# The opening of a recommender tower in another order, and its triple products grouped by bank

## The diff under test

W2 is laid out transposed by the host and loaded in four parts straight into the buffer from which TensorE multiplies it, so TensorE's 26 transposes of it and ScalarE's seven copies go; W1 is loaded ahead of W2, and the bias that was loaded with W1 comes after the first part of W2. On VectorE the splits of the dense input and of the top weights, and then the sums for `wide1` (in two stages: the fields of groups A and B once 18 products are out, those of C once all 26 are), come ahead of tile 0's products; `wide2` comes behind them, then the split of the small tables, then tile 1's products. TensorE transposes `wide1` and the dense input, then runs tile 0 to its end, perceptron included; tile 1's triple products and contraction follow with four look-ups among them, and tile 1's perceptron falls into tile 2 as in the loop. In every tile, a bank's four products into `acc_first` now come together and are signalled, and then its four into `acc_second`; ScalarE copies each on its own signal.

```diff
-            sp.dma_start(w2_rows, w2).then_inc(w2_loaded, 16)
             sp.dma_start(w1_rows[:, :], w1.rearrange("i l m -> i (l m)")).then_inc(w1_loaded, 16)
-            sp.dma_start(pair_w[:, PAIRS:W], b1.rearrange("(p o) -> p o", o=1)).then_inc(w1_loaded, 16)
+            for n, (lo, hi) in enumerate(zip(W2_PARTS, W2_PARTS[1:])):
+                sp.dma_start(w2_t[:, lo:hi, :], w2[:, lo:hi, :]).then_inc(w2_loaded[n], 16)
+                if n == 0:
+                    sp.dma_start(pair_w[:, PAIRS:W], b1.rearrange("(p o) -> p o", o=1)).then_inc(b1_loaded, 16)
...
+            def make_wide1():
+                dve.wait_ge(ring_emptied, SUMS_FROM + C0)
+                settle()
+                add_wide1((
+                    (A0, NA, 0, FIELDS, [(B0, NB_, 0, FIELDS, B0, 1)]),
+                    (B0, NB_, ROW_B, WID_B, [(A0, NA, B0, 1, 0, FIELDS)]),
+                ))
+                dve.wait_ge(ring_emptied, SUMS_FROM + FIELDS)
+                step(nc.vector.tensor_copy(wide1[:, :, WITHIN], sums[:, :, PAIRS]))
+                add_wide1((
+                    (A0, NA, 0, FIELDS, [(C0, NC, 0, FIELDS, C0, 1)]),
+                    (B0, NB_, ROW_B, WID_B, [(C0, NC, ROW_B, WID_B, NB_, 1)]),
+                    (C0, NC, ROW_C, NC, [(A0, NA, C0, 1, 0, FIELDS), (B0, NB_, ROW_B + NB_, 1, 0, WID_B)]),
+                ))
+                dve.sem_inc(wide_ready, 1)
...
-            dve.wait_ge(ring_filled, SUMS_FROM)
-            set_ones(0)
+            split_dense()
+            split_top()
+            make_wide1()
             product_tile(0, 0, look=False)
-            make_weights()
-            split_top()
-            split_dense()
+            make_wide2()
+            split_small()
             product_tile(0, 1, look=False)
-            split_small()
             dve.wait_ge(row_of_ready, 1)
             find_rows(0, 0, 0, 0)
             add_parts(0, 0, 0, 0, 0)
...
-            pe.wait_ge(w2_loaded, 16)
-            for n, job in enumerate(w2_jobs):
-                bank = take_bank(W2_FROM + n)
-                for x, j in enumerate(job):
-                    ins = nc.tensor.transpose(bank[:, P * x:P * (x + 1)], w2_rows[:, :, j], identity[:, :])
-                ins.then_inc(ring_filled, 1)
...
+                wait_for(pe, triples_copied, i * (2 * BANKS_PER_BLOCK) + 2 * (n - 1) - 1)
+                for x in range(BANK_STEPS):
+                    t = BANK_STEPS * s + x
+                    ins = nc.tensor.matmul(
+                        acc_first[n % 2][0:FIRST, FIELDS1 * G * x:FIELDS1 * G * (x + 1)],
+                        pairs[half % 2][:, t, 0:FIRST],
+                        diag[half % 2][:, t, :, :].rearrange("p j g -> p (j g)"), start=True, stop=True)
+                ins.then_inc(triples_done, 1)
+
                 wait_for(pe, triples_copied, i * (2 * BANKS_PER_BLOCK) + 2 * (n - 1))
                 for x in range(BANK_STEPS):
                     t = BANK_STEPS * s + x
-                    nc.tensor.matmul(
-                        acc_first[n % 2][0:FIRST, FIELDS1 * G * x:FIELDS1 * G * (x + 1)],
-                        pairs[half % 2][:, t, 0:FIRST],
-                        diag[half % 2][:, t, :, :].rearrange("p j g -> p (j g)"), start=True, stop=True)
                     ins = nc.tensor.matmul(
                         acc_second[n % 2][0:SECOND, SECOND_FIELDS * G * x:SECOND_FIELDS * G * (x + 1)],
...
-            for n in range(BANKS_PER_TILE):
-                triple_banks(0, n)
-            weights_by_feature()
-            sum_triples(0, 0, 0, FIELDS)
+            def first_tile():
+                for n in range(BANKS_PER_TILE):
+                    triple_banks(0, n)
+                second_weights_by_feature()
+                sum_triples(0, 0, 0, FIELDS)
+                pe.wait_ge(ring_emptied, JOBS)
+                sum_cross(0, 0)
+                sum_pairs(0, 0)
+                pe.wait_ge(dense_w_loaded, 16 * STACK)
+                for r in range(RESULTS):
+                    mlp_result(0, 0, r)
+
+            def second_tile():
+                for n in range(BANKS_PER_TILE):
+                    triple_banks(0, BANKS_PER_TILE + n)
+                look_up(0, 0, 0, 0)
+                sum_triples(0, 1, 0, TRIPLES_FIRST)
+                look_up(0, 0, 0, 1)
+                sum_triples(0, 1, TRIPLES_FIRST, FIELDS)
+                look_up(0, 1, 0, 0)
+                look_up(0, 1, 0, 1)
+
+            first_weights_by_feature()
             dense_by_feature()
-            tile(0, 1)
+            first_tile()
+            second_tile()
...
-    laid["L0_rec_W2"] = given["L0_rec_W2"][:, :, order]
+    laid["L0_rec_W2"] = given["L0_rec_W2"][:, :, order].transpose(1, 2, 0)
```

More of the change, by code:

```diff
@@ L97 @@
 STACK = len(DENSE_PAIRS)
+W2_PARTS = (0, 4, 10, 18, FIELDS)
 def build(nc, dense_ctx, ids, tables, w_top1, b_top1, w_top2, b_top2, w_top3, w1, b1, w2, b2, ids_small, rows8, rows10, out):
@@ L164, in build @@
         wide2 = sb("wide2", [P, SLOTS, GRAM])
-        w2_rows = pairs[1].rearrange("p t c -> p (t c)")[:, 0:H1 * FIELDS].rearrange(
-            "p (i j) -> p i j", j=FIELDS)
         w2_t = weights1[:, 0:FIELDS, :]
@@ L192, in build @@
         w1_loaded = sem("w1_loaded")
-        w2_loaded = sem("w2_loaded")
+        b1_loaded = sem("b1_loaded")
+        w2_loaded = [sem(f"w2_loaded{i}") for i in range(len(W2_PARTS) - 1)]
         dense_loaded = sem("dense_loaded")
@@ L232, in build @@
         y_stored = sem("y_stored")
-        w2_jobs = [range(j, min(j + 4, FIELDS)) for j in range(0, FIELDS, 4)]
         dense_jobs = [range(t, t + 4) for t in range(0, TILES, 4)]
@@ L238, in build @@
         wide2_jobs = [range(j, min(j + 4, SLOTS)) for j in range(0, SLOTS, 4)]
-        W2_FROM = 0
-        SUMS_FROM = W2_FROM + len(w2_jobs)
+        SUMS_FROM = 0
         WIDE1_FROM = SUMS_FROM + FIELDS
-        WIDE2_FROM = WIDE1_FROM + len(wide1_jobs)
-        DENSE_FROM = WIDE2_FROM + len(wide2_jobs)
-        JOBS = DENSE_FROM + len(dense_jobs)
+        DENSE_FROM = WIDE1_FROM + len(wide1_jobs)
+        WIDE2_FROM = DENSE_FROM + len(dense_jobs)
+        JOBS = WIDE2_FROM + len(wide2_jobs)
         CROSS_AFTER, PAIRS_AFTER = 1, 2
@@ L320, in _ @@
                 sp.dma_start(dense_w[DENSE * n:DENSE * (n + 1), :], top_parts[:, b, :]).then_inc(dense_w_loaded, 16)
-            sp.wait_ge(wide_ready, 1)
+            sp.wait_ge(wide_ready, 2)
             sp.wait_ge(wide_own, OWN_COPIES)
@@ L409, in _ @@
             nc.vector.tensor_copy(identity_b[:, :], identity[:, :]).then_inc(identity_b_ready, 1)
-            nc.vector.memset(wide2[:, :, :], 0.0).then_inc(consts_ready, 1)
-            set_diag(0)
-            dve.wait_ge(w1_loaded, 32)
+            dve.wait_ge(w1_loaded, 16)
             lm = w1_rows[:, :].rearrange("p (l m) -> p l m", m=FIELDS)
@@ L429, in _ @@
             dve.wait_ge(pair_w_ready, 3)
+            dve.wait_ge(b1_loaded, 16)
             nc.vector.tensor_copy(sums[:, ONE, :], pair_w[:, :]).then_inc(wide_step, 1)
+            nc.vector.memset(wide2[:, :, :], 0.0).then_inc(consts_ready, 1)
+            set_diag(0)
+            set_ones(0)
             steps = [1]
@@ L440, in step, with strided, add_wide1 @@
                 ins.then_inc(wide_step, 1)
[L442 to L459, removed]
+            def strided(first, stride, n, lo, num, by):
+                v = sums_flat[:, first:first + stride * n].rearrange("p (l x) -> p x l", x=stride)
+                return v[:, lo:lo + by * (num - 1) + 1:by, :]
+            def add_wide1(groups):
                 for second in (False, True):
@@ L472, in make_weights, with make_wide2 @@
                     settle()
+            def make_wide1():
[13 more added lines that the diff above has]
+                dve.sem_inc(wide_ready, 1)
+            def make_wide2():
                 by_c = wide2[:, 0:NC, 0:CROSS].rearrange("p c (a b) -> p c a b", b=NB_)
@@ L480, in make_weights @@
                         rows_a[:, B0:C0, :, C0 + c].rearrange("p b a -> p a b"), ALU.add))
-                step(nc.vector.tensor_copy(wide1[:, :, WITHIN], sums[:, :, PAIRS]))
                 w_a = pair_w[:, 0:ROW_B].rearrange("p (l m) -> p l m", m=FIELDS)
@@ L603, in product_tile @@
                     dst = pairs[half % 2]
-                    wait_for(dve, triples_done, i * BANKS_PER_BLOCK + BANKS_PER_HALF * (half - 1))
+                    wait_for(dve, triples_done, i * (2 * BANKS_PER_BLOCK) + 2 * BANKS_PER_HALF * (half - 1))
                     for g in range(G):
@@ L665, in look_up, with first_weights_by_feature @@
                 ins.then_inc(look_done, 1)
-            pe.wait_ge(w2_loaded, 16)
-            for n, job in enumerate(w2_jobs):
-                bank = take_bank(W2_FROM + n)
-                for x, j in enumerate(job):
-                    ins = nc.tensor.transpose(bank[:, P * x:P * (x + 1)], w2_rows[:, :, j], identity[:, :])
-                ins.then_inc(ring_filled, 1)
             pe.wait_ge(pair_w_ready, 3)
```

(36 more changed lines are left out.)

## What the kernel has to compute

```python
e = jnp.stack([tbl_0[ids[:, 0]], ..., tbl_25[ids[:, 25]]], axis=1)      # 2048 x 26 x 32

def _cin_layer(x_prev, x0, W, b):
    return jnp.einsum('bik,bjk,hij->bhk', x_prev, x0, W) + b[None, :, None]

x1 = _cin_layer(e, e, W1, b1)            # W1: 128 x 26 x 26
x2 = _cin_layer(x1, e, W2, b2)           # W2: 128 x 128 x 26
z = jnp.sum(jnp.concatenate([x1, x2], axis=1), axis=-1)
h = jnp.concatenate([z, dense_ctx], axis=1)
h = jnp.maximum(h @ W_top1 + b_top1, 0.0)
h = jnp.maximum(h @ W_top2 + b_top2, 0.0)
y = h @ W_top3
```

## Baseline

| What | Value |
|---|---|
| Time, median of 3 runs (lowest to highest) | 532.32 us (531.65 to 533.51) |
| The profiled execution: its own time; its span | 533.36 us; 531.6 us |
| Busy share of the span: PE, DVE, POOL, ACT | 90%, 70%, 66%, 33% |
| Granted clock of TensorE, mean | 0.958 |
| VectorE's products of tile 0: from, to | 37.9, 54.7 us |
| VectorE's sums for the weights (wide1, then wide2): from, to | 54.7, 72.6 us |
| VectorE's products of tile 1: from, to | 78.4, 95.2 us |
| VectorE's splitting of the small tables: from, to | 95.2, 102.0 us |
| First half of tile 2 ready for TensorE | 125.8 us |
| Triple products of tile 1 from the third bank on; loop begins (tile 2) | 108.0; 135.9 us |
| Start of the last gather on POOL | 453.0 us |

### Its profile

The page is one execution under the profiler, slowest core; times in us unless marked ns, Lnnn a source line. Parts: engine busy times, 40 slices in busy tenths (PEclk is TensorE's granted clock), DMA queues, the critical chain, the costliest instruction groups (busy, mean ns, idle before and its releaser), DMA issues.

```text
span 531.6 us, 12359 instructions
## 1 busy us (share of the span) xinstructions
PE 478.1 (90%) x4643; PEld 457.9 (86%) x4643; DVE 370.3 (70%) x1175; ACT 178.1 (33%) x515; POOL 348.5 (66%) x340
## 2 busy tenths in 40 slices
PE   3944746199999999999999999999999999999997
PEld 3524746199999999999999999999999999999996
DVE  5019999968687777869696868686868686848100
ACT  3741731123242424242424242424233232433232
POOL 6777877877776777777777777777777777100000
PEclk9985969589999999999999999999999999999999
DMA  7210014211212021212112121212121212000000
GB/s 211 72 15 12 12 18 111 73 15 19 48 17 49 14 53 12 47 19 40 26 29 38 23 43 20 45 20 45 20 46 19 47 18 49 8 9 6 8 5 2
DMA packets 25031, 18.39 MB, mean 35 GB/s; under 512 B 11023, under 2 KB 22603, under 8 KB 24878
## 3 DMA queue, kind: packets, MB, share of 16 engines
q0 software_dynamic: 10624, 5.46, 9.5%
q1 hardware_dynamic: 14382, 12.61, 7.5%
HBM read 15.48 MB, written 0.01 MB: 29 GB/s over the span
## 4 chain that ended last, share of the span: by engine, by line
PE 79%; DVE 13%; POOL 5%; issue 2%; DMA 1%; ACT 0%; DVEq 0%
PE acc_first L723 21%; PE acc_z L744 17%; PE acc_second L727 15%; PE acc_look L661 6%; PE acc_mlp L804 6%; POOL rows L381 5%; PE acc_z L753 4%; PE acc_mlp L795 3%; PE acc_mlp L796 3%; DVE late L469 2%; DVE diag L608 2%; PE acc_mlp L810 2%; DVE pairs L611 2%; DVE pairs L618 1%; DVE sums L557 1%
## 5 line engine op out<-in xcount | busy, mean ns | idle before, releaser
L381 POOL DMA_INDIRECT rows<-in_tbl,ids_all x332 | 347.7, 1047 | 104.7 <-issue 102.6
L723 PE MATMUL acc_first<-diag,pairs 128*127 128x108 f32 x1024 | 206.7, 284 | 15.5 <-DVE pairs L618 15.5
L723 PEld LDWEIGHTS acc_first<-diag,pairs 128*127 128x127 f32 x1024 | 156.7, 193 | 20.2 <-DVE pairs L618 16.4
L727 PE MATMUL acc_second<-diag,pairs 128*99 128x96 f32 x1024 | 172.5, 251 | 0.0
L727 PEld LDWEIGHTS acc_second<-diag,pairs 128*99 128x99 f32 x1024 | 134.9, 169 | 0.0
L910 ACT COPY trip<-acc_first 127x432 f32<-127x432 f32 x128 | 66.3, 518 | 166.0 <-PE acc_second L727 158.0
L608 DVE COPY diag<-raw 32x416 f32<-32x416 f32 x128 | 72.8, 569 | 52.8 <-PE acc_second L727 49.5
L744 PE MATMUL acc_z<-trip,weights 127*128 127x128 f32 x832 | 99.6, 277 | 1.0 <-ACT weights L876 1.0
L744 PEld LDWEIGHTS acc_z<-trip,weights 127*128 127x128 f32 x832 | 95.3, 192 | 2.1 <-ACT weights L876 1.2
L611 DVE TENSOR_TENSOR pairs<-raw 128x288 f32<-128x288 f32 (+8 forms) x288 | 71.1, 316 | 0.0
L661 PE MATMUL acc_look<-sums 125*128 125x96 bf16 x700 | 35.9, 210 | 14.8 <-DVE sums L557 14.7
(11 more groups left out here) (97 smaller groups left out, 399.3 us busy)
## 6 DMA issues: line engine op xcount, KB each, us to landing
sums<-in_ids_small SPq DMA_DIRECT2D x15, 375.0 KB
rows<-in_tbl,ids_all POOLq DMA_INDIRECT x332
gram<-trip SPq DMA_DIRECT2D x112, 9.0 KB
pairs<-in_L_rec_W SPq DMA_DIRECT2D x1, 1664.0 KB, 6.8
trip<-trip SPq DMA_DIRECT2D x90, 13.5 KB
top<-in_W_top SPq DMA_DIRECT2D x2, 512.0 KB
sums<-in_rows SPq DMA_DIRECT2D x1, 625.0 KB
w_rows<-in_L_rec_W SPq DMA_DIRECT2D x1, 338.0 KB, 7.5
```

The costliest lines, as they stand in the source:

```text
L381: nc.gpsimd.indirect_dma_start(out=rows[t % 2][:, EMB * f:EMB * (f + 1)], out_offset=None, in_=tables[f], in_offset=bass.IndirectOffsetOnA ...
L723: nc.tensor.matmul(acc_first[n % 2][0:FIRST, FIELDS1 * G * x:FIELDS1 * G * (x + 1)], pairs[half % 2][:, t, 0:FIRST], diag[half % 2][:, t, ...
L727: ins = nc.tensor.matmul(acc_second[n % 2][0:SECOND, SECOND_FIELDS * G * x:SECOND_FIELDS * G * (x + 1)], pairs[half % 2][:, t, FIRST:COLS] ...
```

## On the chip

New time over old: 0.9852, so faster.

The changed kernel takes 524.50 us (median of 4 runs, 523.51 to 525.93) against 532.33 us (4 runs, 531.65 to 533.51): a ratio of 0.9852, 95% interval 0.9826 to 0.9877. Run again beside other kernels it took 524.68 us against 533.30 us, 0.9834 (0.981 to 0.9859). The profiled execution took 523.64 us (span 521.9 us) against 533.36 us (531.6 us), so the two traces differ by 9.7 us, somewhat more than the medians.

A forecast was written before the change was run, and what follows sets the result against it. The prediction took TensorE to bound the kernel from 108 us on; 532.3 us less 10.5 for the opening and 1.5 for the grouping gave about 520 us, with 512 to 526 us holding it 8 times in 10.

The forecast's parts named there:

- TensorE bounds the kernel from the loop on: Loop from 108 us: TensorE busy 27.60 of 27.60 us a tile, VectorE needing 21.35; loop start and TensorE's pace move the end.
- the opening gives 10.5 us: Before the loop: weight sums moved before 37.9 us let TensorE owe at 121 us what it owed at 135.9; about 10.5 us.
- the time at which tile 2's first half is ready: End of the opening on VectorE: after look-ups near 106 us and the one-hots, tile 2's first half ready near 121 us.
- the forecast chain: Opening: first weights near 39 us, tile 0's products 56, second weights 61, small tables 75, tile 1 to 92, look-ups 106.
- this order makes TensorE run tile 0 out of the way: Opening: tile 0's contraction and perceptron are done by 121 us, so TensorE then owes what it owed at 135.9 us.
- tile 2 loses some 4 us behind VectorE's one-hots: Tile 2: TensorE's look-up must wait for one-hots that VectorE makes behind the second half, some 4 us.
- the grouping gives 1.5 us: 512 pairs of products at 0.40 us, 206 us in all: a smaller cost of alternating gives a few us at most, counted 1.5.
- the gathers bind only if TensorE gains much over 30 us: Gathers through the loop: they run ahead without waiting, end near 454 us and bind only if TensorE gains much over 30 us.

## Looking back

### Why the prediction was right, and where it was off

The main cause of the gain: the sums of the large weights, some 14 us of VectorE, run while it would otherwise wait for tile 0's gathers, and TensorE does work of tiles 0 and 1 in the gaps of the opening, so that it ends tile 2 at 156.6 us instead of 163.0. Up to there it stands idle for 10.9 us less, and 4.5 us of this go again in work that now runs at a low granted clock. With VectorE's old order put back (these sums and the splits behind tile 0's products, the small tables behind tile 1's) the kernel took 548.5 us, and TensorE, which then waited 40.7 us for the first weights, ended tile 2 at 182.7 us. With TensorE's old order put back instead, 4.3 of the 6.4 us stayed. What W2's direct load does for this was not tested by itself: with it the 26 products, whose results the sums need, begin at 6.4 us instead of 12.7 and are out by 29 us instead of 32.5. The second cause is the grouping of the products: a loop tile takes 27.49 us of TensorE instead of 27.74, 3.3 us over the 13 tiles behind; with the old alternation put back the step was 27.74 us again. In the traces this is 6.4 + 3.3 = 9.7 us; the medians show 7.8 us (524.5 against 532.3), and 8.6 us in a second set of runs.

Point by point:

- That TensorE bounds the kernel from the loop on, so that the moment at which tile 2 begins passes to the end: right. TensorE is busy for 27.49 of 27.49 us in a loop tile after, and what was won by tile 2 is still there at the end.
- That the opening gives 10.5 us: the direction and the mechanism were right, the size was off; the trace has 6.4 us. (The forecast's own terms, 135.9 less 121 us, less some 4 us in tile 2, make 10.9 us.) The step that failed is the time at which tile 2's first half is ready, forecast as 121 us and in fact 125.8 us, exactly as in the kernel before. Up to 61 us the forecast chain holds within a microsecond or two (first weights 38.6 us for 39, tile 0's products 56.5 for 56, second weights 61.1 for 61). Then tile 1's rows came in only at 79.5 us where 75 was forecast: VectorE waited 9.05 us for the load of the small tables, split them by 77.1 us, and waited another 2.4 us for tile 1's own gathers. The forecast counted no gathers here, though the last of tile 1's ended on GpSimd at 74.1 us before; after, it ended at 77.2. And TensorE was still in tile 0's perceptron until 93.3 us, at a granted clock of 0.63, when tile 1's first half had been ready since 88.9 us; one wait in there, 5.6 us, was for the small copies within memory that the contraction needs. They were issued from 65.85 us on, right behind ScalarE's last copy of tile 0 at 65.55 us, but came in only at 77.8 us. Just ahead of them the load of the small tables had been issued, and up to 76.5 us all transfers together moved 138 GB/s, then 39 (that the load delayed them was not tested). So tile 1's triple products ended at 106.1 us and not at 99, and the look-ups behind them at 111.2 us and not at 106. VectorE waited for them.
- That this order makes TensorE run tile 0 out of the way: right, but it is the smaller part, if any. With TensorE's old order and all else changed, tile 2 ended at 158.8 us, 2.1 us later; 4.3 of the 6.4 us come without it. The 2.1 us are not clear of what the opening differs by from trace to trace (156.0 to 158.7 us with both new orders). Without VectorE's new order, TensorE's is part of the 548.5 us kernel.
- That tile 2 loses some 4 us behind VectorE's one-hots: 3.85 us, but only 1.42 us of it is that wait. The rest falls where TensorE's clock is low, granted at 0.57 in the first 5.5 us of tile 2, behind a gap of 6.6 us in which TensorE had no work.
- That the grouping gives 1.5 us: it gives 3.3 us. The term was argued as a cost of alternating products, without a row for its size. The traces put only 0.11 of the 0.25 us a tile there, 1.4 us over 13 tiles, about what was forecast. The other 0.14 us lie at the start of the contraction, which no longer seems to wait for ScalarE's copy of the last bank, because the first bank of the two is now signalled, and copied, while TensorE fills the second; the forecast had no term for that.
- That the gathers bind only if TensorE gains much over 30 us: wrong, and it nearly mattered. The forecast took the gathers' end, 454 us, as fixed; in the trace after the last one starts at 465.3 us instead of 453.0. Twenty gathers, one tile's, took 27.6 us as a rule, as long as TensorE's 27.49 us, where they took 26.4 before. In a second execution of the changed kernel one loop tile took 28.71 us behind gathers; in the first none did. With one gather less in each tile none did either, for a median of 523.8 against 524.7 us.

The errors partly cancelled: 4.1 us less from the opening, 1.8 us more from the grouping, and another 1.9 us less because the medians differ less than the profiled executions. Had the grouping given its 1.5 us, the time would have been some 526.3 us, just above the range of 512 to 526 us; that the range held is in part luck, since the 0.14 us a tile which made up for the opening were not in the forecast.

What stays open: why the times of kernels with the new opening spread by 1.9 to 7.0 us from execution to execution, where those of the kernel before spread by 1.9 to 4.8 us. In part it is the gathers: loop tiles longer than their usual step cost 9.2 us in the trace with tile 2's first two look-ups moved ahead on TensorE, 3.0 us in that with the old alternation of the products put back, 1.7 us in the second of the changed kernel and 1.4 us in that with TensorE's old order put back. But taking one gather out of each tile did not narrow the spread (522.4 to 526.7 us), and the end of tile 2 differed by up to 2.7 us between traces. And moving tile 2's two look-ups ahead, to bring its products forward, did not bring them forward, as the next two look-ups then held VectorE; a version with all four ahead was not tried.

### What to carry to other kernels

When an opening is rearranged, follow the chain across the engines: work that moves into one engine's wait (here 14 us of sums into the wait for gathers) pays only as far as the next engine gets its work earlier, so read when each engine enters the steady loop and what it still owes there. In a loop that one engine fills, look at each hand-over to another engine: grouping the products by bank and signalling each bank as soon as it is done, not together with the next one, gave 0.25 us in each tile here, of which 0.14 us seem to be the signal's. And an engine that seems to have slack, such as the gathers that ended 78 us ahead of the kernel's end, must be priced again at its pace beside the new order, since that pace can change.

### What the hardware showed that was not expected

The gathers became slower, though there are as many of them and of the same size. A gather on GpSimd took 0.94 us as a rule; between 160 and 440 us of the kernel after, all 35 of the 201 gathers that took over 1.2 us overlapped VectorE's products of two inputs, and those beside anything else took 1.17 us at most. GpSimd's timeline, and then VectorE's, in one such place after:

```profile
207.62 0.98 POOL L383 DMA_INDIRECT rows<-in_tbl,ids_all  x1 [0.30 <-issue]
208.91 1.84 POOL L383 DMA_INDIRECT rows<-in_tbl,ids_all  x1 [0.30 <-issue]
211.06 1.31 POOL L383 DMA_INDIRECT rows<-in_tbl,ids_all  x1 [0.30 <-issue]
212.67 0.95 POOL L383 DMA_INDIRECT rows<-in_tbl,ids_all  x1 [0.30 <-issue]
```

```profile
208.85 1.28 DVE L625 TENSOR_TENSOR pairs<-raw 128x128 f32<-128x128 f32 x8
210.05 1.50 DVE L628 TENSOR_TENSOR pairs<-raw 128x1296 f32<-128x1296 f32 x1
211.47 2.59 DVE L567 TENSOR_SCALAR sums<-sums,row_of 125x640 bf16<-125x640 f16 x8
```

The gather begun at 208.91 us ends at 210.75, inside the long product of two inputs (from its start to the next it is 2.15 us, against 1.25 us as a rule), and the next, begun at 211.06 inside it, takes 1.31 us; when VectorE goes on to operations of one input at 211.47 us, the gathers are back at 0.95 us. In the kernel before only 3 of 208 took over 1.35 us in the same stretch, after it 18 of 201: there VectorE waited for TensorE, here it waits for the gathers, 54.4 us in all between 160 and 480 us. That it therefore starts its products at a set distance behind a tile's last gather, and so meets the same gathers each time, would explain the difference; it was not tested. The Trainium skill says in "GPSIMD Engine Reference", section Specifications, that GpSimd shares its interfaces to on-chip memory with VectorE and contends with instructions of two inputs from it; the 1.84 us here beside two-input products, against 0.95 us beside operations of one input, agree. But two inputs alone do not settle it: 78 of the 201 gathers overlapped such products, and the 37 of them that met only the first nine of a half tile (128x288 and smaller) took 1.02 us at most; of the 41 that met the later ones, 35 took over 1.2 us. In the kernel before also 78 of 208 overlapped, but 20 took over 1.2 us. No run here took the overlap away, so this is a coincidence in the traces, not a cause that was shown.
